# Keys and values of twelve sequences projected ahead of an attention, and scores computed twice in two attentions

**Profiler page.** The page is one execution under the profiler, slowest core; times in us unless marked ns, Lnnn a source line. Parts: engine busy times, 40 slices in busy tenths (PEclk is TensorE's granted clock), DMA queues, the critical chain, the costliest instruction groups (busy, mean ns, idle before and its releaser), DMA issues. The chain is left out here.

```text
span 1713.2 us, 38864 instructions
## 1 busy us (share of the span) xinstructions
PE 1630.3 (95%) x12068; PEld 1294.2 (76%) x12068; DVE 1181.0 (69%) x3494; ACT 967.3 (56%) x2713; POOL 930.9 (54%) x1247
## 2 busy tenths in 40 slices
PE   7999799989899999999999999989998999999998
PEld 4788478858647777777777777768886888977886
DVE  4787766637667777776777777547886576647775
ACT  4677445547535666656666566447873244437775
POOL 2356676558555555555455554333677244457762
PEclk9999999999999999999999999999999999999999
DMA  4333286565110000000000000012444345542200
GB/s 154 104 99 120 75 253 209 173 222 189 48 81 6 5 4 4 5 5 5 4 4 5 6 4 5 6 50 82 142 151 154 121 135 154 151 145 75 70 27 26
DMA packets 79672, 140.31 MB, mean 82 GB/s; under 512 B 11728, under 2 KB 61104, under 8 KB 77296
## 3 DMA queue, kind: packets, MB, share of 16 engines
q1 hardware_dynamic: 65744, 98.22, 19.0%
q0 software_dynamic: 13728, 39.60, 6.3%
HBM read 84.88 MB, written 50.82 MB: 79 GB/s over the span
## 5 line engine op out<-in xcount | busy, mean ns | idle before, releaser
L1730 PE MATMUL L1f_psQ<-L1f_xT,arena 128*128 128x128 f32 x1408 | 174.0, 277 | 0.9 <-ACT L1f_xT L1804 0.9
L1730 PEld LDWEIGHTS L1f_psQ<-L1f_xT,arena 128*128 128x128 f32 x1408 | 171.0, 193 | 4.5 <-ACT L1f_xT L1804 1.1
L1604 POOL TENSOR_TENSOR L1f_pr<-L1f_pr,L1f_rs 128x512 f32<-128x512 f32 x64 | 66.6, 1041 | 173.1 <-DVE L1f_rs L1906 118.2
L1822 ACT ACTIVATE L1f_sg<-L1f_psQ,vec1f 128x128 f32<-128x128 f32 x192 | 63.5, 364 | 132.0 <-PE L1f_psQ L1730 128.2
L2131 POOL DMA_INDIRECT outs_L2f<-L2f_tiles_ys,L2f_tiles_spot x79 | 76.4, 967 | 105.3 <-DVE L2f_tiles_spot L2415 88.7
L1658 PE MATMUL L1f_psQ<-arena,L1f_hT 128*128 128x512 f32 x256 | 118.4, 605 | 0.6 <-ACT L1f_hT L1811 0.6
L1614 POOL TENSOR_TENSOR L1f_rot<-L1f_qn,L1f_sinT 128x256 f32<-128x256 f32 x128 | 117.8, 952 | 0.0
L1597 POOL TENSOR_TENSOR L1f_rn<-L1f_ss,L1f_root_c 128x8 f32<-128x8 f32 x64 | 105.3, 1647 | 16.8 <-DVE L1f_ss L1896 14.0
L2131 POOL DMA_INDIRECT outs_L0f<-L0f_tiles_ys,L0f_tiles_spot x79 | 76.0, 962 | 42.9 <-ACT L0f_tiles_ys L2290 34.9
L1773 ACT ACTIVATE L1f_pr<-L1f_psS,L1f_mx 128x128 f32<-128x128 f32 x256 | 73.1, 373 | 41.2 <-DVE L1f_mx L1869 41.2
L1945 DVE SCALAR_TENSOR_TENSOR L1f_hid<-L1f_psQ,vec1f,L1f_sg 128x128 f32<-128x128 f32 x192 | 60.7, 343 | 51.1 <-ACT L1f_sg L1822 51.0
(11 more groups left out here) (531 smaller groups left out, 4641.2 us busy)
## 6 DMA issues: line engine op xcount, KB each, us to landing
L0f_tiles_xs<-rows_L0f SPq DMA_DIRECT2D x79, 144.0 KB
L2f_tiles_xs<-rows_L2f SPq DMA_DIRECT2D x79, 144.0 KB, 2.4
arena<-in_w_L2f SPq DMA_DIRECT2D x8, 1120.0 KB, 5.9
arena<-in_w_L1f SPq DMA_DIRECT2D x8, 1088.0 KB, 7.6
L1x_got<-outs_L0f SPq DMA_DIRECT2D x16, 512.0 KB, 3.7
L3x_got<-outs_L2f SPq DMA_DIRECT2D x16, 512.0 KB, 3.3
arena<-in_w_L0f SPq DMA_DIRECT2D x8, 768.0 KB, 4.7
rows_L0f<-zero SPq DMA_DIRECT2D x31, 144.0 KB
```

What stands on the lines that cost most here:

```text
L1604: nc.gpsimd.tensor_tensor(a, a, rs[:, s.p, 4 * r:4 * r + 4].unsqueeze(2).broadcast_to([P, 4, P]), ALU.mult).then_inc(s_scaled, 1)
L1730: mm = nc.tensor.matmul(out, w, xT[:, k], start=(k == 0), stop=(k == KC - 1), skip_group_check=True)
```

**Starting point.**

| | before |
|---|---|
| Time, median of 3 | 1715.2 us |
| Time of the profiled execution | 1715.03 us |
| Span of the profile | 1713.2 us |
| TensorE (PE) busy | 1630.3 us, 95% |
| VectorE (DVE) busy | 1181.0 us, 69% |
| ScalarE (ACT) busy | 967.3 us, 56% |
| GpSimd (POOL) busy | 930.9 us, 54% |
| Granted TensorE clock, mean | 0.994 |

**Computes.**

```python
for n in range(4):
    x = x + tanh(g_xattn[n]) * xattn[n](layernorm(x), ctx)
    x = x + tanh(g_ffn[n])   * ffn[n](layernorm(x))

# xattn[2] and xattn[3]: 16 heads of 16 columns, 128 queries, 128 keys
q = (x @ Wq + bq) heads;  k = (ctx @ Wk + bk) heads;  v = (ctx @ Wv + bv) heads
attn = softmax(q k^T / sqrt(16), axis=-1)      # over the keys
out = (attn v) @ Wo + bo
# ffn[1]: two layers of local attention (8 heads of 64) with a gated MLP
# ffn[2]: 16 experts, top 4, and a shared expert;  ffn[3]: a complex filter in frequency
```

**Change tried.**

1. In L2x and L3x the function `broad_attention` takes the place of `heads_attention`. It computes the scores as before and takes their row maxima. It then computes the scores again with keys on the partitions and queries along the bank, so that no exponential has to be turned. The negated maxima, which now belong to the columns, are split in two bfloat16 parts, turned by one small product, spread by VectorE over 512 columns and added to the scores by a product with ones. The exponential is then one instruction for each bank of 512 columns, written straight to pT. The 16 transposes and the four copies of turned banks fall away; some pieces change engine or order (hT is copied by ScalarE, keys get three buffers).
2. The keys and values of the first 12 sequences of L2x are projected in the opening of L1f, in groups of 2, 3, 4 and 3. The last three groups take the place of the 24, 28 and 22 unused products. ScalarE writes them in their final form to a staging tile, and they go to DRAM and are loaded again in L2x. L0x keeps the old function.

```diff
@@ new function broad_attention (otherwise as heads_attention), TensorE
+            def peaks(s):
+                if s.n == 0:
+                    spin(nc, c, psP[:, 1], 7)
+                pe.wait_ge(s_split, s.n + 1)
...
+                nc.tensor.matmul(psP[:, 0, 0:P], split[:, :, :].rearrange("p g m -> p (g m)"), c.ident16[:, :],
+                                 start=True, stop=True).then_inc(s_peak, 1)
+            def flipped(s):
+                for j in range(4):
+                    for g in range(4):
+                        if j == 0:
+                            pe.wait_ge(s_mx, s.n * 4 + g + 1)
+                        r = slice(32 * g, 32 * g + 32)
+                        nc.tensor.matmul(psS[:, g, j * P:(j + 1) * P], kEO[r, s.n % 3, j // 2, j % 2], qT[r, s.p, j // 2],
+                                         start=(j == 0), stop=False, skip_group_check=True)
+                pe.wait_ge(s_X, s.n + 1)
+                for g in range(4):
+                    r = slice(32 * g, 32 * g + 32)
+                    nc.tensor.matmul(psS[:, g], c.ones16[r, :], peak[r].rearrange("p j q -> p (j q)"),
+                                     start=False, stop=True, skip_group_check=True).then_inc(s_R, 1)
...
+            each_round([(scores, 0)] + [(at(weigh, g), -1) for g in range(4)] + [(keys, 2)] + [(filtered, -4)] * (store is not None)
+                       + [(values_in, 1)] + [(logits, -4)] * (route is not None)
+                       + [(turn_in, 2), (turn_back, -1), (peaks, 0), (flipped, 0), (output, -2), (turn_out, -1), (queries, 2)]
...
@@ ScalarE
+            def exps(s, g):
+                act.wait_ge(s_R, s.n * 4 + g + 1)
+                after(act, s_pv, s.n * 4 - 3 + g)
+                nc.scalar.activation(pT[:, g], psS[:, g], ACT.Exp).then_inc(s_exp, 1)
...
@@ VectorE
+            def parts(s):
...
+                nc.vector.tensor_copy(split[:, :, 0:4], top).then_inc(s_hi, 1)
+                dve.wait_ge(s_hi, s.n + 1)
+                nc.vector.tensor_tensor(split[:, :, 4:8], top, split[:, :, 0:4], ALU.subtract).then_inc(s_split, 1)
+            def spread(s):
+                dve.wait_ge(s_peak, s.n + 1)
+                after(dve, s_R, s.n * 4)
+                nc.vector.tensor_tensor(peak[:, :, :], psP[:, 0, 0:P].unsqueeze(1).broadcast_to([P, 4, P]),
+                                        c.pick[:, :].unsqueeze(2).broadcast_to([P, 4, P]), ALU.mult).then_inc(s_X, 1)
...
+            each_round([(bias_row, 2)] + [(at(tops, g), 0) for g in range(4)] + [(parts, 0)] + [(filtered, -4)] * (store is not None)
+                       + [(spread, 0), (divide, -1), (output, -2)]
...
@@ local_layers, TensorE and ScalarE
-        FILL = (24, 28, 22)
+            def context_product(j):
...
+                for o in range(KC):
+                    for k in range(KC):
+                        nc.tensor.matmul(bank[:, o * P:(o + 1) * P], wk[:, k, o * P:(o + 1) * P], cT[:, j % 2, k],
+                                         start=(k == 0), stop=(k == KC - 1))
+                for k in range(KC):
+                    mm = nc.tensor.matmul(bank[:, D:2 * D], cT[:, j % 2, k], wv[:, k], start=(k == 0), stop=(k == KC - 1))
+                mm.then_inc(s_kv.sem, 1)
...
-                if s.n < len(FILL):
-                    spin(nc, c, psP[:, 0], FILL[s.n])
+                if s.n < 3:
+                    pe.wait_ge(s_vx, s.n + 1)
+                    after(pe, s_x, s.n - 1)
+                    for j in group(s.n + 1):
+                        context_product(j)
...
+            def context_copy(j):
...
+                for k in range(KC):
+                    for e in range(2):
+                        nc.scalar.activation(spread[:, k, e], bank[:, k * P:(k + 1) * P], ACT.Identity, scale=c.parity[:, e, 0:1],
+                                             bias=bkp[:, k, e:e + 1])
+                nc.scalar.activation(kept_v[:, i].rearrange("p (h d) -> p h d", h=H16)[:, :, 0:DH],
+                                     bank[:, D:2 * D].rearrange("p (h d) -> p h d", h=H16), ACT.Copy).then_inc(s_ek.sem, 1)
...
-            heads_attention(nc, c, "L2x", 4, loads=("L2f",), route=r)
+            broad_attention(nc, c, "L2x", 4, loads=("L2f",), route=r, given=given)
...
-        heads_attention(nc, c, "L3x", 6, gathered=r, store=(out, 7))
+        broad_attention(nc, c, "L3x", 6, gathered=r, store=(out, 7))
```

More of the change, by code:

```diff
@@ L67 @@
 C_PAD = C_STEP + TILES
-CONSTS = C_PAD + TILES
+C_PICK = C_PAD + TILES
+CONSTS = C_PICK + 4
 BATCHES = tuple((i, 2) for i in range(0, NB, 2))
@@ L266, in wait, with __init__ @@
         eng.wait_ge(self.loaded[name], 16 * n)
+GIVEN_GROUPS = (2, 3, 4, 3)
+GIVEN = sum(GIVEN_GROUPS)
+SPENT = ((("L0x", 32), ("L1x", 48)), (("L0f", 128), ("const", 48)), (("x0", 16), ("x1", 16)), (("x2", 16), ("x3", 16)))
+assert GIVEN % 2 == 0
+class Counted:
+    def __init__(self, sem, seen):
+        self.sem, self.seen = sem, seen
+class Given:
+    def __init__(self, nc, name, loaded, products, copies):
+        self.dram = nc.dram_tensor(f"given_{name}", (GIVEN, P, 2, 512), F32).ap()
+        self.s_ctx, self.s_kept, self.s_keys, self.s_values = (
+            [Counted(loaded[n], seen) for n, seen in pair] for pair in SPENT)
+        self.s_products, self.s_copies = Counted(products, 1), Counted(copies, 1)
 class Chain:
@@ L460, in running_sum, with heads_attention @@
         a, b = b, (run2 if b is run else run)
-def heads_attention(nc, c, name, gate, mask=None, loads=(), route=None, gathered=None, store=None):
+def heads_attention(nc, c, name, gate, mask=None, loads=(), route=None, gathered=None, store=None, given=None):
+    G = GIVEN if given is not None else 0
     with Phase(nc, name) as ph:
@@ L511, in heads_attention @@
         s_ctx = [ph.sem("ctx0"), ph.sem("ctx1")]
+        if given is not None:
+            s_kd, s_vd = given.s_keys, given.s_values
         (s_zero, s_low, s_b, s_bo, s_bias, s_ln, s_T, s_hT, s_K, s_kc, s_k, s_Q, s_q, s_V, s_vx, s_S,
@@ L562, in context_in, with given_keys, given_values @@
             def context_in(s):
-                after(sp, s_V, s.n - 1)
+                if s.n < G:
+                    return
+                after(sp, s_V, s.n - 1 - G)
                 sp.dma_start(cT[:, s.p], c.dram["ctxT"][s.n]).then_inc(s_ctx[s.p], 16)
+            def given_keys(s):
+                if s.n < G:
+                    if s.n < 2:
+                        sp.wait_ge(given.s_kept[s.p].sem, given.s_kept[s.p].seen + 16 * (G // 2))
+                    after(sp, s_S, 4 * s.n - 4)
+                    sp.dma_start(kEO[:, s.p].rearrange("p k e t -> p (k e t)"), given.dram[s.n, :, 0]).then_inc(s_kd[s.p].sem, 16)
+            def given_values(s):
+                if s.n < G:
+                    if s.n == 0:
+                        sp.wait_ge(s_zero, 2)
+                    after(sp, s_pv, 4 * s.n - 4)
+                    sp.dma_start(vx[:, s.p].rearrange("p h d -> p (h d)"), given.dram[s.n, :, 1]).then_inc(s_vd[s.p].sem, 16)
             def get(s):
@@ L580, in _ @@
             each_round([(mask_in, 6), (rows_in, 10)] * (mask is not None) + [(context_in, 3)] + [(get, 8)] * (gathered is not None)
-                       + [(weights_in, 0)] + [(spare_rows, 0)] * (route is not None) + [(store_out, -5)] * (store is not None), low_t, high_t)
+                       + [(weights_in, 0)] + [(spare_rows, 0)] * (route is not None)
+                       + [(given_keys, 2), (given_values, 1)] * (given is not None) + [(store_out, -5)] * (store is not None), low_t, high_t)
             if store is not None:
@@ L609, in keys @@
             def keys(s):
-                pool.wait_ge(s_kc, s.n + 1)
+                if s.n < G:
+                    return
+                pool.wait_ge(s_kc, s.n + 1 - G)
                 for eo in range(2):
@@ L694, in scores @@
                         pe.wait_ge(s_m, 2)
-                pe.wait_ge(s_k, s.n + 1)
+                if s.n < G:
+                    pe.wait_ge(s_kd[s.p].sem, s_kd[s.p].seen + 16 * s.h + 16)
+                else:
+                    pe.wait_ge(s_k, s.n + 1 - G)
                 pe.wait_ge(s_q, s.n + 1)
@@ L738, in keys @@
                     response(1)
-                pe.wait_ge(s_ctx[s.p], s.h * 16 + 16)
+                if s.n < G:
+                    if s.n < 2:
+                        spin(nc, c, psS[:, 3], 3)
+                    pe.wait_ge(s_hT, s.n + 1)
+                    project(wq, hT, s, s_Q)
+                    return
+                pe.wait_ge(s_ctx[s.p], (s.h - G // 2) * 16 + 16)
                 if s.n < 2:
@@ L747, in queries @@
                     spin(nc, c, psS[:, 3], 3)
-                pe.wait_ge(s_kc, s.n + 1)
+                if s.n < G:
+                    return
+                pe.wait_ge(s_kc, s.n + 1 - G)
                 project(wq, hT, s, s_Q)
             def values_in(s):
+                if s.n < G:
+                    return
                 after(pe, s_pT0, 2 * s.n - 2)
@@ L910, in keys @@
```

(95 more changed lines are left out.)

642 lines of the change are left out of this document (639 added, 3 removed).

**Effect.** The edit hardly moved the run time (+0.39%).

With the change the kernel takes 1722.47 us (median of 10 runs, 1720.13 to 1726.15) beside 1715.48 us before (11 runs). The ratio is 1.0039, with a 95% interval of 1.0027 to 1.0051: slower by about 6.7 us. The profiled execution took 1722.67 us, with a span of 1720.8 us and a mean granted TensorE clock of 0.984.

What follows compares the result with a forecast made beforehand. The prediction took TensorE and ScalarE together to bind the two attentions before, and a longer chain on one set of score banks after. 1715 us less 35 us in their rounds plus 4 us of costs gave 1684 us, range 1662 to 1706 us.

Steps and rivals of the forecast that it cites:

- 35 us saved in the rounds of the two attentions: L2x and L3x: 8.4 and 8.7 us a sequence over 15 periods each save 18 and 17 us.
- 2 us paid in the opening of L1f: Opening of L1f: ten projections and their copies fit ScalarE's waits; 2 us added for the first group and what does not fit.
- 2 us for longer last chains: Ends of L2x and L3x: the last sequence's longer chain costs each attention about 1 us.
- None of these loads then sets the period: L2x and L3x after the change: no engine's load sets the period; a longer chain of 8.4 us does.
- the prediction's premise that both engines bind the attentions: L2x and L3x before: TensorE and ScalarE together bind them, at 9.6 and 9.8 us a sequence.
- the chain: L2x and L3x: scores, maxima, split, turn, spread, second addition, exponentials and handovers to the next scores, 8.4 us.
- the 8.4 us of the sum: L2x: period of one sequence, summed from the pieces from its scores to the next scores.
- The strongest counter-case of the prediction: Attentions: maxima, spreading, exponentials on one bank set exceed 10 us; 1738 us at 10.5; chance of slower by over 0.2%: 0.09.
- the main sum: Whole kernel: 1715 - 35 + 4 = 1684 us.

**Why the prediction was wrong.**

The prediction was 1684 us, between 1662 and 1706 us: 35 us saved in the rounds of the two attentions (L2x at 8.4 us a sequence, L3x at 8.7 us), 2 us paid in the opening of L1f, 2 us for longer last chains. Measured were 1722.47 us, 0.39% slower than before (0.27 to 0.51%).

**The main cause.** Two costs, and a gain in the attentions that did not reach the total. The projections moved into the opening of L1f do not pay: alone, with every tile of the program where it was before ("in place" below), they made the kernel slower by 0.23% (0.11 to 0.36%), about 4 us. And four more columns in the tile of constants, which moved all tiles behind it by 16 bytes, slow down work that the change does not touch: alone, as unused columns in the kernel before, they cost 0.31% (0.21 to 0.42%), about 5.4 us. In the changed kernel their price is less certain: with the four columns put into an unused tile, so that nothing moved, the whole change was 0.25% slower than before (0.10 to 0.39%) and not 0.39%, and these two intervals overlap. The new attention alone, in place, changed nothing measurable (0.9997, 0.9983 to 1.0010).

Term by term, in the traces before and after: the rounds of L2x gave 7.0 us and not 18, those of L3x 11.3 us and not 17; the opening of L1f cost 16.8 us and not 2; the end of L2x and the entry of L3x cost 9.5 us, where the prediction had 2 us for longer last sequences. Not in the sum were 3.8 us more in the later rounds of L1f and 3.7 us less on the way into L2x. With 0.5 us less in the rest this is the 7.6 us by which the span grew.

**The opening of L1f was the single term that failed worst.** The prediction put it at 2 us, because ScalarE waited 18.8 us there in three waits, and ten projections and about 18 us of copies would fit. By the maxima of the third sequence, at 539.4 us for 522.6 us, it cost 16.8 us. The wait of one engine is not room for two. A projection comes first on TensorE and is then copied by ScalarE, and the copies of turned queries and keys stand behind both. The room on TensorE was just the length of the unused products (16.5 us by the timeline: they end when the rotated queries and keys are ready, at 516.3 us in the third round). The first group of two, for which nothing was taken away, held everything behind it by 3.8 us. The other ten projections last 18.9 us by the same timeline, 2.4 us more than the unused products, and they wait 3.3 us for contexts that land late and once 3.2 us for a bank. Behind them TensorE waits 6.8 us for ScalarE's copies of the turned keys, 4.3 us more than before. These five make 17.0 us of the 16.8 us measured; smaller differences both ways are left out. With ScalarE's copies of the ten left out, the third maxima came 66.4 us after L1f began, for 72.8 us with them and 55.9 us before: the copies held 6.4 us, and 10.5 us remained.

L2x gave back less. With the projections alone, in place, the third maxima came 18.4 us later than before, 1.9 us of it from before L1f began (468.5 us for 466.65 us), so 16.5 us were spent. Saved were 3.3 us before the first maxima of L2x and 11.0 us in its rounds (133.4 for 144.4 us), 14.3 us in all.

**"None of these loads then sets the period" was wrong in L3x.** Here are eight rounds of L3x (length, then busy time of TensorE, its weight loads, VectorE, ScalarE and GpSimd, granted clock), before:

```profile
1579.70:1660.10 80.40, 79.64 (x820) 67.44 (x820) 64.43 (x151) 59.92 (x192) 56.89 (x101) 1.00 0.15 47
```

And after:

```profile
1596.30:1671.10 74.80, 74.80 (x992) 62.00 (x988) 60.18 (x153) 38.55 (x88) 58.19 (x101) 1.00 0.16 51
```

TensorE is busy in all 74.80 us, at the full granted clock of 1.00 (2.4 GHz), while ScalarE is busy in 38.55 us. A round takes 9.35 us for 10.05 us before. TensorE is the limit on both sides, busy in 79.64 of 80.40 us before, and its work shrank by little. ScalarE was busy in 59.92 us of them: the prediction's premise that both engines bind the attentions did not hold for ScalarE here, nor in the last nine intervals of L2x before (TensorE 85.97 and ScalarE 68.93 of 88.10 us). TensorE in one round (start, length):

```profile
1637.79 0.22 PE L1566 MATMUL L3x_psP<-ident,L3x_split 128*128 128x128 bf16 x1
1637.93 1.17 PE L1575 MATMUL L3x_psS<-L3x_qT,L3x_kEO 32*128 32x128 f32 x32
1638.93 0.39 PE L1580 MATMUL L3x_psS<-L3x_peak,ones 32*128 32x512 bf16 x4
1639.25 1.13 PE L1672 MATMUL L3x_psP<-slot,L3x_oT 128*128 128x256 f32 x4
```

From start to start the small turn takes 0.14 us, the second scores 1.00 us and the addition of the maxima 0.32 us: 1.5 us, against 2.2 us of transposes saved. The difference is the 0.7 us that a round gained. A sum of TensorE's whole round, filter product and its turn included, would have shown it; the prediction had only its changed terms.

**In L2x the chain seems to be the limit, as forecast, but it is longer once the routing has begun.** The first five intervals (from one sequence's maxima to the next's), with loaded keys and values and little routing, took 7.4 to 8.0 us, under the 8.4 us of the sum. The last nine average 10.0 us ((1294.5 - 1204.3) / 9), for 9.8 us before. VectorE from 1234.60 us on, at the end of such a round:

```profile
1234.60 0.34 DVE L2036 TENSOR_SCALAR place_L2f<-L2x_put 128x8 uint32<-128x8 f32 x1
1234.67 2.48 DVE L1914 TENSOR_REDUCE L2x_nmx<-L2x_psS 128x4 f32<-128x512 f32 x4
```

The scores of this sequence were complete at 1232.3 us, and VectorE takes their maxima 2.4 us later, behind its routing pieces. Every second sequence from the eighth to the fourteenth shows this lag, of 2.0 to 2.5 us. TensorE waits, too, 9.4 us in all for the split maxima, and over the last nine intervals no engine is busy throughout:

```profile
1204.30:1294.50 90.20, 78.56 (x1087) 62.77 (x1076) 70.22 (x254) 43.64 (x106) 54.78 (x78) 0.94 0.46 151
```

The granted clock is 0.94 there: TensorE, idle for 11.6 us of this stretch in pieces of up to 2.5 us, is granted half its clock (1.2 GHz) three times for 3.4 us. Each time it follows, about 1 us later, the end of one of its three longest waits there (2.5, 2.1 and 2.0 us). Before, it was idle for 2.1 us in the corresponding 88.1 us and granted all of its clock. No run took the routing out, so that the routing lengthens the chain, and how these parts share the loss, is read from the trace alone. With all keys computed in L2x the rounds are no shorter than before: with the new attention alone, in place, they took 146.2 us in its trace and before 144.4 us.

**The end of L2x and the entry of L3x cost 9.5 us.** From the 16th maxima of L2x to the first expert tile it is 72.1 us for 68.0 us, at a granted clock of 0.88 for 0.95, and the entry of L3x took 38.7 us for 33.3 us, at 0.91 for 1.00. The end of L3x, where the prediction had 1 us for a longer chain, took 23.4 us for 23.8 us. In the new order TensorE projects the first keys of L3x before it turns the first rows, and their context landed 3.2 us late. With the first two contexts loaded ahead of all else the whole kernel came to 1.0020 of before (1.0008 to 1.0033), about 3.3 us better, with intervals that overlap.

**The granted clock had no term, and it moved.** The kernel before was granted 0.988 to 0.996 over 29 runs, and the new attention alone, in place, 0.982 to 0.991 over twelve on the same chip. In both kernels the time follows the clock: the twelve runs go from 1710.49 us at 0.991 to 1720.98 us at 0.982. At 0.989 to 0.991 the new attention took 1710.49 to 1712.69 us (three runs) and the kernel before 1716.28 to 1720.70 us (five runs). So at an equal clock it would be some 6 to 8 us faster, an estimate from these runs, and the lower clock takes that back. In the trace of the whole change TensorE's half clock in the last nine intervals of L2x follows its longest waits, as said. No run held the clock, so this part of the missing gain is argued and not shown.

**The address of a tile was not thought of.** L1f took 568.2 us from its third to its last maxima with the change, 568.6 us in the kernel before with the four unused columns, and 564.4 us before. Three kernels with the old addresses (the whole change, the attention alone, the projections alone) took 564.1 to 564.4 us. With the tiles of the whole change moved by 64 bytes in place of 16 it was 574.1 us, and the whole change 1.21% slower than before (1.06 to 1.37%).

The strongest counter-case of the prediction, chains of over 10 us a sequence on one set of banks, came about for the last nine intervals of L2x alone, at 10.0 us. Its price of 1738 us for 10.5 us a sequence leaves out the 4 us that the main sum adds for the opening and the ends. The kernel did end slower, but mostly for other reasons than this one.

**What to carry to other kernels.**

Filler products that end just when the data come are free, and real work in their place is free only if it fits that engine's gap to the end, with its loads, banks and the copies that follow; the wait of the next engine is not the size of that gap. Before an engine's load is traded for another's, sum up the whole round of the engine that is busy throughout: it gains only the difference of its own terms (here 0.7 us of 10.05 us). Compare two kernels at the same granted clock as well as by their medians. And when a change touches a tile that others are allocated behind, time the kernel before with the same shift, or put the addition where nothing moves; without that run, up to 0.3% would have been laid on the wrong part.

**What the runs showed of the hardware.**

The start of the tiles in SBUF changed the time of work that is otherwise the same, over eleven traces: 564.1 to 564.4 us for the stretch of L1f from its third to its last row maxima in the four with the old addresses, 568.2 to 568.6 us in the six with 16 bytes more, 574.1 us in the one with 64 bytes more. In the kernel before, 560 to 1060 us, without and then with the 16 bytes (busy, mean ns | idle before):

```profile
L1773 ACT ACTIVATE L1f_pr<-L1f_psS,L1f_mx 128x128 f32<-128x128 f32 x208 | 59.3, 372 | 28.7 <-DVE L1f_mx L1869 28.7
...
L1896 DVE TENSOR_SCALAR L1f_ss<-L1f_ss 128x8 f32<-128x8 f32 x52 | 9.9, 190 | 1.8
```

```profile
L1773 ACT ACTIVATE L1f_pr<-L1f_psS,L1f_mx 128x128 f32<-128x128 f32 x208 | 59.8, 381 | 34.3 <-DVE L1f_mx L1869 34.3
...
L1896 DVE TENSOR_SCALAR L1f_ss<-L1f_ss 128x8 f32<-128x8 f32 x52 | 11.1, 213 | 1.8
```

The mean lengths of these two groups grew by 2 and by 12%, and the waits between engines grew. The kernels in place load the same four columns, to another place, and keep the short stretch, so it is not the load itself. The mechanism stays open: which tile it is, and what about its address, was not tried. The Trainium skill, page "SBUF — State Buffer", section "Operand start alignment", says that float32 operands may start at any multiple of 4 bytes, and that the runs behind this timed nothing; both shifts are such multiples, and these runs are a case in which the start has a price.
